# A three-stage block without barriers between its stages, with the weight fold, two tile passes and the squares moved

### What is the reference?

```python
x = x + 0.5 * ffn(layernorm(x))      # stage 1
x = x + mixer(layernorm(x))          # stage 2
x = x + 0.5 * ffn(layernorm(x))      # stage 3, the same weights as stage 1

def ffn(h):                          # 6 weights, 1024 x 1024, 4 bits + scales + rank-32 term
    for blk in range(3):
        y = linear(h, 2*blk); y = gelu(layernorm(y)); h = linear(y, 2*blk + 1) + h
    return h

def mixer(u):                        # DI = 2048, 32 heads of 64, state 128, conv of 4 taps
    z, xBC, dt = split(u @ W_in)
    dt = softplus(dt + dt_bias); xBC = silu(causal_dwconv(xBC)); x, B, C = split(xBC)
    y = ssd(x * dt, -exp(A_log) * dt, B, C) * silu(z)
    return layernorm(y, norm_w, norm_b) @ W_out
```

### What does the change do?

The barriers go; waits on single semaphores take their place. The fold of W_out gets four staging places instead of two (two of them in the stage-1 weight buffer), and starts a phase sooner. The hook of tile 2, the norm of tile 2 and all of tile 3's last pass move into the mixer's prologue. ScalarE's squares of the gated output go to GpSimd. The loads of the first two weights of stage 3 are issued ahead of the last tile's output slices, those of the next two after the last output add. Two z projections move from the first state loop into the prologue. Four of the tile stores go to the sync queue, with semaphores of their own.

```diff
-    WOUT_PE = {(1, 10, 3): 0, (1, 10, 6): 1, (2, 9, 6): 2, (1, 11, 2): 3, (1, 11, 5): 4,
-               (2, 10, 3): 5, (2, 10, 6): 6, (2, 11, 4): 7}
+    WOUT_PE = {(2, 8, 4): 0, (1, 10, 2): 1, (1, 10, 6): 2, (2, 9, 4): 3, (1, 11, 2): 4,
+               (1, 11, 6): 5, (2, 10, 4): 6, (2, 11, 3): 7}
...
     def wo_f(och):
-        return qf[:, (och % 2) * 2 * D:(och % 2 + 1) * 2 * D]
+
+        i = och % 4
+        return wf[:, (4 + i) * 2 * D:(5 + i) * 2 * D] if i < 2 else qf[:, (i - 2) * 2 * D:(i - 1) * 2 * D]
...
-            seq = ["st0", 6, 7, 8, 9, "st1", 10, 11, 12, 13, "st2", 14, 15, "st3"]
+            seq = ["st0", 8, 9, 10, "st1", 11, 12, 13, "st2", 14, 15, "st3"]
...
     def dve_mixer(e):
-        e.memset(ap=state[:], constant=0.0)
-        e.memset(ap=hal[:], constant=0.0)
-        e.memset(ap=expa[:], constant=0.0).then_inc(s["mset"], 1)
-        dve_ln_apply(e, 6)
-        dve_hook(e, 0, 3)
+
+        e.wait_ge(s["wdqst0"], 256)
+        e.wait_ge(s["wdqst1"], 256)
+        e.memset(ap=hal[:], constant=0.0).then_inc(s["mset"], 1)
+        dve_hook(e, 0, 2)
+        e.memset(ap=expa[:], constant=0.0)
...
+        dve_ln_mid(e, 6)
         for j in range(16):
...
-            if j == 0:
+            if 1 <= j < 3:
+                dve_ln_scale(e, 6, j - 1)
+            if 3 <= j < 5:
+                dve_ln_shift(e, 6, j - 3)
+            if 5 <= j < 7:
+                dve_hook_half(e, 0, 3, j - 5)
+            if j == 7:
+                dve_cast(e, 7)
+            if j == 9:
                 dve_ln_mid(e, 7)
-            if 2 <= j < 4:
-                dve_ln_scale(e, 7, j - 2)
-            if 4 <= j < 6:
-                dve_ln_shift(e, 7, j - 4)
+            if 11 <= j < 13:
+                dve_ln_scale(e, 7, j - 11)
+            if 13 <= j < 15:
+                dve_ln_shift(e, 7, j - 13)
...
-    def act_ysq(e, t, j):
-
-        e.wait_ge(s["yg"], t * 16 + j + 1)
-        e.activation(out=zslot(t, j), in_=yb[:, j * 512:(j + 1) * 512],
-                     func=AF.Square).then_inc(s["ysqz"], 1)
...
+    def pool_ysq(e, t, j):
+
+        e.wait_ge(s["yg"], t * 16 + j + 1)
+        y = yb[:, j * 512:(j + 1) * 512]
+        e.tensor_tensor(out=zslot(t, j), in0=y, in1=y, op=OP.mult).then_inc(s["ysqz"], 1)
...
     def sp_mixer(e):
...
         for u in MIXORDER:
+            if u == ("in", 0, 2):
+                store_half(e, 0, 4)
+                store_half(e, 0, 5)
+            elif u == ("in", 0, 4):
+                sp_x(e, 0, 15)
+            elif u == ("in", 0, 14):
+                store_half(e, 0, 6)
+                store_half(e, 0, 7)
             if u in WORDER[NWI:]:
                 sp_wi(e, u)
+                sp_cd(e, u)
             elif u[0] == "o":
+                if u == ("o", 3, 0):
+
+
+                    e.wait_ge(s["projmm"], len(WORDER))
+                    e.wait_ge(s["stmm"], 64)
...
+                    sp_w(e, 0)
+                    sp_w(e, 1)
                 sp_wo(e, u)
-
-        e.wait_ge(s["projmm"], len(WORDER))
...
-        sp_w(e, 0)
-        sp_w(e, 1)
-        e.wait_ge(s["ydmm"], 64)
+        e.wait_ge(s["oadd"], 32)
         sp_w(e, 2)
         sp_w(e, 3)
-
-
-    def stage_end(e, k):
-        e.drain().then_inc(s["phase"], 1)
-        e.wait_ge(s["phase"], 5 * k)
...
         def _(e):
             pe_ffn(e, 0)
-            e.drain().then_inc(s["phase"], 1)
             pe_mixer(e)
-            e.drain().then_inc(s["phase"], 1)
-
-            e.wait_ge(s["oadd"], 32)
             pe_ffn(e, 1)
```

More of the change, by code:

```diff
@@ L225, in mixer_order @@
         order += [("z", 0, 0), ("z", 0, 1), ("cv", 0, 0), ("cv", 0, 1)]
-        order += [("z", 0, j) for j in range(2, 6)]
+        order += [("z", 0, j) for j in range(2, 8)]
         order += [("tok", 0, 0), ("bt", 0, 0), ("G", 0, 0), ("dt", 1, 0)]
@@ L350, in xdram, with wait_store @@
         return src.rearrange("(c p) t -> p c t", p=128)[:, 4 * h:4 * h + 4, t * 512:(t + 1) * 512]
-    def stores_on_slot(j):
-        return len([i for i in range(8, j + 1) if i % 3 == j % 3])
+    def wait_store(e, j):
+        if j == 12:
+            e.wait_ge(s["xsa"], 16)
+        elif 12 < j < 16:
+            e.wait_ge(s["xsb"], 48)
+        else:
+            e.wait_ge(s["xst%d" % (j % 3)], 16 * len([i for i in range(8, j + 1)
+                                                      if i % 3 == j % 3 and not 12 <= i < 16]))
     def ln_in(e, L, h):
@@ L458, in pe_linear @@
                 pe_bank_free(e, call, G)
+            elif call == 1:
+                e.wait_ge(s["oadd"], 25 + max(i for i in range(8) if UPOS[("o", 3, i)] % 4 == G))
             for dc in range(8):
@@ L479, in pe_linear @@
                     pe_ln(e, call * 8 + 2 + n)
-                if call == 0 and (which, n) == (2, 11):
-                    pe_ln(e, 6)
         if call == 0 and which == 1 and n >= 10:
@@ L702, in pe_mixer @@
         pe_conv(e, 0, 1)
-        for j in range(2, 6):
+        for j in range(2, 8):
             pe_proj(e, ("z", 0, j))
-        pe_ln(e, 7)
         pe_tok(e, 0)
@@ L709, in pe_mixer @@
         pe_proj(e, ("dt", 1, 0))
+        pe_ln(e, 6)
         for j in range(16):
@@ L715, in pe_mixer @@
                 pe_xp(e, 0, j - 3)
+            if j == 9:
+                pe_ln(e, 7)
         pe_conv(e, 0, 17)
@@ L914, in dve_res, with dve_hook_half @@
                                in1=hchunk(och, t), op0=OP.add, op1=OP.add).then_inc(s["res"], 1)
+    def dve_hook_half(e, call, t, h):
+        j = (8, 16)[call] + 2 * t + h
+        e.wait_ge(s["xl%d" % (j % 3)], 16 * (j // 3 + 1))
+        e.wait_ge(s["res"], (call * 12 + 8 + t) * 8 + 4 * h + 4)
+        e.scalar_tensor_tensor(out=xhalf(j).rearrange("p (c t) -> p c t", c=4),
+                               in0=htile(t, h), scalar=0.5,
+                               in1=xhalf(j).rearrange("p (c t) -> p c t", c=4),
+                               op0=OP.mult, op1=OP.add).then_inc(s["x1"], 1)
     def dve_hook(e, call, t):
         for h in range(2):
[L918 to L924, removed]
+            dve_hook_half(e, call, t, h)
         if call == 0:
@@ L1005, in dve_ffn @@
                 k0 = 8 + 4 * n
-                if call == 0 and n == 10:
-                    dve_mprep(e)
-                    dve_wprep(e)
                 if n >= 10:
@@ L1011, in dve_ffn @@
                     if call == 0:
-                        dve_wout(e, (0, 3)[n - 10])
+                        dve_wout(e, (1, 4)[n - 10])
                 if n == 0 and call == 0:
@@ L1027, in dve_ffn @@
                 dve_sq(e, N, 0)
-                if call == 0 and n >= 10:
-                    dve_wout(e, (1, 4)[n - 10])
                 dve_sq(e, N, 1)
@@ L1033, in dve_ffn @@
                 dve_cast(e, L0 + 2 + n)
+            if call == 0 and n == 8:
+                dve_mprep(e)
+                dve_wprep(e)
             late = call == 0 and n in (9, 10)
@@ L1036, in dve_ffn @@
                 dve_ln_mid(e, n - 5)
-            if n == 11:
+            if call == 1 and n == 11:
                 dve_hook(e, call, 2)
@@ L1057, in dve_ffn @@
                         dve_ln_mid(e, L0 + 2 + n)
-                    if call == 0 and n == 11:
-                        dve_ln_mid(e, 6)
                 if och == 6 and n < 2:
@@ L1138, in dve_yo @@
         e.wait_ge(s["eac"], k + 1)
+        if k == 0:
+            e.wait_ge(s["wost0"], 64)
+            e.wait_ge(s["wost1"], 64)
         e.tensor_tensor(out=half(yos, k), in0=bank(7), in1=half(eas, k),
@@ L1153, in dve_y @@
             for i in range(13, 16):
[L1154 removed]
+                wait_store(e, i)
         e.tensor_tensor(out=yb[:, j * 512:(j + 1) * 512], in0=half(yts, k),
@@ L1194, in dve_mixer @@
         dve_silu(e, 0, 1)
+        e.memset(ap=state[:], constant=0.0)
         dve_tok(e, 0)
         dve_gmask(e, 0)
+        dve_ln_mid(e, 6)
         for j in range(16):
@@ L1303, in act_wout @@
     def act_wout(e, och):
-        e.wait_ge(s["wof%d" % (och % 2)], 16 * (och // 2 + 1))
+        e.wait_ge(s["wof%d" % (och % 4)], 16 * (och // 4 + 1))
         if och >= 2:
@@ L1328, in act_ffn @@
                     act_ln_sq(e, L0 + 1)
-                if call == 0 and n == 10:
-                    act_wout(e, 0)
                 for och in range(8):
@@ L1346, in act_ffn @@
                 act_ln_r(e, n - 5)
[L1347 to L1350, removed]
+            if call == 0 and n >= 8:
+                act_wout(e, (0, 3, 6, 7)[n - 8])
             if n < 11:
@@ L1357, in act_ffn @@
                 act_ln_r(e, L0 + 2 + n)
-            if call == 0 and n == 11:
-                act_ln_sq(e, 6)
-                act_ln_r(e, 6)
             if n < 11:
@@ L1418, in act_dg @@
             e.wait_ge(s["sgm"], 16 * (t - 1))
+        if t == 0:
+            e.wait_ge(s["wost0"], 64)
         e.activation(out=dgt[:, (t % 2) * 256:(t % 2) * 256 + 256],
@@ L1488, in act_mixer @@
         act_expa(e, 0)
+        act_ln_sq(e, 6)
+        for j in range(6, 8):
```

(90 more changed lines are left out.)

29 lines of the change are left out of this document (8 added, 21 removed).

### What does the profiler show before the change?

How to read it: one execution, slowest core, us unless ns; L and a number is a source line. 1 busy time by engine, 2 the same in 40 slices (tenths; PEclk the granted TensorE clock), 3 DMA queues, 4 the chain that set the end, 5 groups by cost and what they waited for, 6 DMA issues and landing times.

```text
span 1730.5 us, 25443 instructions; the slowest of 8 cores (1718.2 to 1730.5 us)
## 1 busy us (share of the span) xinstructions
PE 1477.5 (85%) x7459; PEld 651.8 (38%) x7459; DVE 952.6 (55%) x1308; ACT 824.5 (48%) x1210; POOL 382.1 (22%) x519
## 2 busy tenths in 40 slices
PE   1576989999988659789899999989894888999997
PEld 0122334334343224344444444444341333444443
DVE  4875767586587645357435823753741344243355
ACT  1025344334455336568528743863721544545452
POOL 0100001121133234713741482136020000000000
PEclk9588999999999789999999999999996899999999
DMA  5765454667655354323352345235147001210045
GB/s 163 232 175 122 105 123 105 150 141 158 158 196 207 122 182 120 109 73 91 111 192 90 101 133 175 91 97 189 56 124 223 0 1 49 80 43 0 1 145 172
DMA packets 90075, 207.76 MB, mean 120 GB/s; under 512 B 12708, under 2 KB 22344, under 8 KB 87976
## 3 DMA queue, kind: packets, MB, share of 16 engines
q1 hardware_dynamic: 72920, 147.94, 28.8%
q0 software_dynamic: 15424, 56.40, 11.8%
q10 hardware_dynamic: 1600, 1.80, 0.4%
HBM read 175.27 MB, written 53.87 MB: 132 GB/s over the span
## 4 chain that ended last, share of the span: by engine, by line
PE 67%; DVE 10%; issue 8%; DMA 7%; ACT 4%; POOL 2%; SPq 1%; ACTq 1%; DVEq 0%; POOLq 0%
PE ps L462 33%; PE ps L535 12%; PE ps L687 5%; PE ps L546 3%; PE ps L418 2%; PE ps L657 2%; PE ps L608 1%; PE ps L609 1%; PE ps L374 1%; ACT ybuf L1300 1%; PE ps L394 1%; DMA ybuf<-lbr 1%; PE ps L404 1%; DMA out<-xh 1%; DMA out<-xr 1%
## 5 line engine op out<-in xcount | busy, mean ns | idle before, releaser
L462 PE MATMUL ps<-hb,wbuf 128*128 128x512 bf16 x1536 | 370.1, 400 | 70.5 <-DVE hb L799 27.8
L462 PE MATMUL ps<-ybuf,wbuf 128*128 128x512 bf16 x1536 | 349.0, 385 | 19.1 <-DVE hb L912 10.4
L535 PE MATMUL ps<-hb,wi 128*128 128x512 bf16 x1120 | 269.8, 390 | 23.0 <-DMA wi<-winb 11.5
L462 PEld LDWEIGHTS ps<-hb,wbuf 128*128 128x128 bf16 x1536 | 152.7, 102 | 282.0 <-issue 127.6
L462 PEld LDWEIGHTS ps<-ybuf,wbuf 128*128 128x128 bf16 x1536 | 151.0, 99 | 208.7 <-issue 36.6
L1283 ACT ACTIVATE ybuf<-ps,bc_sb 128x512 bf16<-128x512 f32 x192 | 128.6, 685 | 187.2 <-PE ps L462 187.2
L912 DVE SCALAR_TENSOR_TENSOR hb<-ps,bc_sb,hb 128x512 bf16<-128x512 f32 x192 | 141.2, 748 | 116.6 <-PE ps L462 116.2
L535 PEld LDWEIGHTS ps<-hb,wi 128*128 128x128 bf16 x1120 | 110.1, 100 | 162.3 <-issue 43.9
L1300 ACT ACTIVATE ybuf<-ybuf,lnb_sb,lnw_sb 128x512 bf16<-128x512 bf16 x192 | 138.4, 804 | 0.3
L897 DVE TENSOR_TENSOR sqb<-ybuf 128x2048 bf16<-128x2048 bf16 x48 | 60.5, 1279 | 139.3 <-ACT ybuf L1283 139.2
L1566 POOL DMA_DIRECT2D wdq<-wbuf x48 | 27.2, 566 | 402.8 <-DVE wbuf L857 216.7
(11 more groups left out here) (170 smaller groups left out, 2054.7 us busy)
## 6 DMA issues: line engine op xcount, KB each, us to landing
wi<-winb SPq DMA_DIRECT2D x140, 256.0 KB, 2.9
qi<-wqt SPq DMA_DIRECT2D x48, 512.0 KB, 8.3
xh<-xin SPq DMA_DIRECT2D x16, 1024.0 KB, 10.2
wo<-woutb SPq DMA_DIRECT2D x64, 256.0 KB, 3.5
out<-xh POOLq DMA_DIRECT2D x14, 1024.0 KB, 6.2
wdq<-wbuf POOLq DMA_DIRECT2D x48, 256.0 KB, 6.6
wbuf<-wdq SPq DMA_DIRECT2D x48, 256.0 KB, 9.9
cd<-cdgb SPq DMA_DIRECT2D x72, 128.0 KB, 2.1
```

Source lines behind the costliest of these rows:

```text
L462: mm = e.matmul(out=bank(G % 3), lhsT=wtile(call, w, dc)[:, och * 128:och * 128 + 128], rhs=hchunk(dc, t) if which == 1 else ychunk(n, dc) ...
L535: mm = e.matmul(out=ubank(u), lhsT=wslot(u)[:, dc * 128:(dc + 1) * 128], rhs=hchunk(dc, t), start=dc == 0, stop=dc == 7)
```

### How long did it take before?

| | before |
|---|---|
| time, median of 3 runs | 1732.93 us (1730.16 to 1752.09) |
| profiled execution, time | 1732.04 us |
| its span, slowest core | 1730.5 us (cores 1718.2 to 1730.5) |
| TensorE (PE) busy | 1477.5 us, 85% |
| VectorE (DVE) busy | 952.6 us, 55% |
| ScalarE (ACT) busy | 824.5 us, 48% |
| GpSimd (POOL) busy | 382.1 us, 22% |
| stage 1 to the mixer | about 550 to 630 us |
| mixer to stage 3 | about 1287 to 1333 us |
| last output matmul of the mixer ends | 1300.6 us |
| a square on ScalarE (L1447), mean | 0.637 us |

### What did the forecast say?

The prediction took order of work, not TensorE's arithmetic, to set the time at both stage borders and in the head loop: 1733 - 25 - 27 - 12 = 1669, then 1673 us for slower squares at loop ends, range 1645 to 1704.

### Did it help?

Faster: a run takes 3.4% less time than it did.

The changed kernel took 1671.83 and 1673.42 us, against 1732.7 us before: a ratio of 0.9656, 95% interval 0.9637 to 0.9676, so 60 us or 3.4% faster. The prediction said 1673 us, with a range of 1645 to 1704.

A forecast was written before the change was run, and what follows sets the result against it.

The forecast's parts named there:

- Second border: Mixer to stage 3: half the weights loaded earlier and no barrier let TensorE continue up to 30 us sooner; 27 taken.
- First border: Stage 1 to mixer: moving or separately buffering the work TensorE waits for removes 25 of 33.8 idle us.
- Head loop: Mixer's head loop: without 16 squares on ScalarE, TensorE becomes the limit; 3 us for each of four tiles, 12 in all.
- slower squares: At each head loop's end: they lose some of the gain, so 1673 us instead of the sum 1669.
- The way it could have ended otherwise: Head loop: GpSimd's 64 squares delay VectorE in full, 58 us come back, about 1731 us; chance of within 2% 0.11.

### Why was the prediction right?

**The main cause.** The new order of work removed waits of TensorE at three places. On the slowest core TensorE's idle time fell from 253.0 to 200.4 us, which is 52.6 of the 60.2 us; the other 7.6 us are busy time for the same 7459 matmuls, at a mean granted clock of 0.951 instead of 0.936. With the fold of W_out, VectorE's pass on tile 2 and that tile's norm put back, the kernel took 1698.9 us, against 1672.6, and the mixer started at 608.5 us instead of 581.9 (609.3 before). With the barrier ahead of stage 3 and the late weight loads put back it took 1697.9 us. With the squares back on ScalarE it took 1682.9 us. The three differences are 26, 25 and 10 us, 62 in all; the ratios, taken against the kernel before as measured beside each, give 21, 20 and 9.5, or 51, and each of them is uncertain by some 4 to 8 us. The measured 60 us lie between. The three parts were not put back all at once.

**Second border, 27 us predicted.** Right in size and in mechanism. The prediction named the barrier ahead of stage 3 and the weight loads that slow the last output rows. With the barrier put back alone the kernel took 12.5 us more, with the late loads alone 6.2 us (7.8 by the ratios), with both 25 us (20 by the ratios), and then ScalarE's first evacuation of stage 3 came 69.1 us after the last tile's sums began, where it came at 69.6 before and at 43.6 in the changed kernel. The loads delay the last add by about 8 us. The barrier holds ScalarE for the landing of the last output store (8.73 us before) and then for GpSimd's own drain (6.12 us), a part that the prediction did not name. From the last tile's sums to the end the profile is 25.9 us shorter.

**First border, 25 us predicted.** The prediction named the waits for the fold's last step, for VectorE's pass on tile 2 and for the mixer's first weights, and took 25 of 33.8 idle us off. The waits were the right ones, and the mixer starts 28.4 us sooner on the slowest core. The term was mis-sized as a net: the prologue, said to have room for the moved work, is 8.7 us longer, so 19.7 us are left. The norm of tile 2 makes some 4 us of that, which it had saved before: it adds 16 matmuls to the prologue (519 instead of 503). The cause of the other 4 to 5 us stays open. With fold, pass and norm put back the prologue has 503 matmuls again and still takes 137.6 us, against 131.8 before; TensorE is busy with them for 106.1 us at a mean granted clock of 0.86, before for 101.8 us at 0.90 (median of the cores). Tile 3's pass moved deeper into the prologue and the two projections that were shifted within it were not tried alone. The barrier, which the prediction named beside them, cost nothing: with it alone put back the kernel took 1669.3 us.

**Head loop, 12 us predicted: the step that failed.** The squares of the gated output moved from ScalarE to GpSimd. The prediction read ScalarE's 65.8 and TensorE's 69.3 busy us of 78 as two engines near the limit, and took 3 us off each tile, the last one too. In equal windows of 66 us in the middle of the loop TensorE was busy 62.33 us before and 62.32 after, while ScalarE went from 57.05 to 50.67: TensorE, busy for 94% of it in both, was nearer the limit of a pair of heads already, and ScalarE's squares did not hold it up. The last tile, whose loop goes from one VectorE instruction to the next (VectorE busy 35.5 of 41 us in both), gained nothing. What was gained is some 3.6 us at the end of each of the other three loops, where ScalarE's in-order queue held the last squares ahead of the activations that TensorE waits for. With the squares back on ScalarE the time from a tile's last mask to its sums went from 10.0 us to 13.7 us, about 1 us more was lost behind the sums, and inside the loops no more than 0.4 us moved. So the loop's end, where the prediction took 4 us off its gain for slower squares, is where the gain was. The kernel took 10.3 us more with the squares back, against 12 predicted: the size came out right for a wrong reason, which is luck. The whole stretch of the three tiles became 14.8 us shorter; some 3 us of that lie inside the first two loops, which stayed short with the squares back, and no run tells their cause.

**The way it could have ended otherwise** was that GpSimd's multiplies hold up VectorE. The prediction put this at 58 us if every square delayed VectorE in full. It does happen to single instructions, here beside the fold's multiply, which both kernels have, and it did not add up: VectorE's busy time is 948.1 us after and 952.6 before. In the changed kernel's timeline:

```profile
548.70 1.22 DVE L806 TENSOR_TENSOR hb<-hb,lr_sb 128x2048 bf16<-128x2048 bf16 x1
548.98 4.40 POOL L1568 TENSOR_TENSOR qi<-qi,nwc_sb 128x2048 f32<-128x2048 f32 x1 [8.81 <-ACT spl L1336]
...
550.49 3.97 DVE L806 TENSOR_TENSOR hb<-hb,lr_sb 128x2048 bf16<-128x2048 bf16 x1
```

The second VectorE multiply took 3.97 us beside GpSimd's and ended 1.1 us after it; the first took 1.22 us. The Trainium skill, page "SBUF — State Buffer", section "Who interferes with whom", says that a VectorE instruction with two SBUF inputs contends with a GpSimd instruction that reads SBUF, and that the one that comes second waits until the other is done; these rows agree. The squares:

```profile
L1171 DVE TENSOR_TENSOR yb<-yts,zs x64: 424/425/1276, 734.5 to 1227.9; 128x512 bf16<-128x512 bf16 x64
L1680 POOL TENSOR_TENSOR zs<-yb x64: 1029/1039/1537, 739.0 to 1228.6; 128x512 bf16<-128x512 bf16 x64
```

(duration in ns, least, median and most). A square takes 1.04 us on GpSimd, more than the 0.9 estimated from its 2048-column multiply and more than ScalarE's 0.64. But few of VectorE's instructions were lengthened by it: its product of two SBUF tiles, whose longest is 1.276 us, keeps a median of 0.425 us.

### What carries over to other kernels?

A wait at a stage border has several parts, so put them back singly and together, and compare ratios and landmarks as well as times. Here the times suggested that parts hide behind each other (barrier 12.5 us, late loads 6.2 us, both 25.3 us), and the ratios (12.0, 7.8 and 20.1 us) did not. A barrier costs what its slowest participant still has in flight: the one whose engines all arrive anyway cost nothing, the one behind the last output store cost 12 us, which on the chain are 6.46 us of the store and 6.12 us of GpSimd's drain. And before work is taken off an engine with a high busy share, look at the order of its queue: what counted here was not the share of the squares in the loop but the last few of them, standing ahead of what TensorE needed.

### What did the runs show of the hardware?

A wait of TensorE costs more than its own length here. Windows of one stretch, 549 to 580 us, first of the kernel before, then of the changed one (columns as above):

```profile
549.00:580.00 31.00, 18.55 (x129) 9.68 (x127) 21.30 (x18) 13.03 (x14) 7.20 (x2) 0.78 0.40 136
549.00:580.00 31.00, 27.64 (x166) 12.78 (x165) 21.43 (x25) 9.88 (x12) 7.99 (x2) 0.94 0.22 78
```

Before, TensorE was idle for 12.5 us of it at a mean granted clock of 0.78, which means that part of the stretch ran at 1.2 GHz instead of 2.4; in the changed kernel it was idle for 3.4 us, at 0.94. With the barrier ahead of stage 3 back, the 24 matmuls after TensorE's wait of 3.48 us took 7.98 us, 0.33 us each, at a mean granted clock of 0.66; back to back at a granted clock of 1.00, 32 matmuls of the same size took 7.07 us, 0.22 us each. The mean over the span of the slowest core rose from 0.936 to 0.951 with the waits gone.

GpSimd's drain at the barrier took 6.12 us on all eight cores, in the kernel before as well as with that barrier put back. A store of an output row took a median of 7.1 us from issue to landing in the stretch with 32 weight loads of 256 KB, and 3.6 us in the one with 16.
